# Products of ones at TensorE's waits between the stages of a four-layer transformer

## The diff under test

A helper issues a number of products of `ones` by itself into 128 columns of a bank that the next real instruction is about to fill. It is called at the places below, with a fixed count for each: before the transpositions of a half (`TURN_GAP`, by stage, half and tile), before the routing products (`ROUTE_GAP`, by layer and half), before two key projections of layer 1 (`KEY_GAP`), before the first scores (`SCORE_GAP`, by layer), at three places of layer 2, and before the ranking products of layer 3 (`RANK_GAP`). `TILE_GAP` and the score count of layer 3 are zero. Nothing reads what the products write.

```diff
+TURN_GAP = {("f0", 1, 3): 7, ("a1", 0, 0): 3, ("f1", 1, 3): 15, ("a2", 1, 0): 2, ("f2", 0, 0): 5, ("f2", 1, 0): 2, ("a3", 1, 0): 17}
+ROUTE_GAP = {(0, 1): 3, (1, 1): 4, (2, 0): 5, (2, 1): 4, (3, 1): 3}
+KEY_GAP = {(-1, 1): 7, (0, 1): 6}
+SCORE_GAP = {0: 17, 1: 8, 3: 0}
+RANK_GAP = (7, 5)
+TILE_GAP = 0
...
+        def keep_busy(block, times):
+
+            for _ in range(times):
+                nc.tensor.matmul(block, ones[:, :], ones[:, :], start=True, stop=True)
+
         def turn_tensor(pe, st, c_, src):
             use = uses["turn", st, c_]
             bank = fill(pe, use)
             for t in range(4):
+                keep_busy(bank[:, t * S:(t + 1) * S], TURN_GAP.get((st, c_, t), 0))
                 pe.wait_ge(sem(f"out_{st}"), 4 * c_ + t + 1)
...
             if c_ == 0 or n == 3:
                 fill(pe, use)
+            keep_busy(P[use[0]][:, 256:384], ROUTE_GAP.get((n, c_), 0))
             after(pe, uses["turn", f"f{n}", c_])
...
                 use = m.use("F", f, b)
+                if n == 1 and (b, f) in KEY_GAP:
+                    keep_busy(fill(pe, uses["turn", "a1", 1])[:, 0:128], KEY_GAP[b, f])
                 bank = fill(pe, use)
...
                         if g == 0:
-
+                            if b == 0:
+                                keep_busy(bank[:, 0:128], SCORE_GAP[n])
                             projected(pe, b, False)
...
                 bank = fill(pe, uses["sim", c_])
+                keep_busy(bank[:, 384:512], 3)
                 after(pe, uses["turn", "a2", c_])
...
             bank = fill(pe, uses["bT"])
+            keep_busy(bank[:, 128:256], 4)
             pe.wait_ge(sem("token_weights"), 1)
...
             bank = fill(pe, use)
+            keep_busy(bank[:, 256:384], RANK_GAP[h])
             pe.wait_ge(sem("chosen3"), h + 1)
...
                 bank = fill(pe, use)
+                if i == 0:
+                    keep_busy(bank[:, 0:128], TILE_GAP)
                 tile_arrived(pe, i)
```

## What the kernel has to compute

```python
    x = x + jnp.tanh(g_xattn[0]) * _L0_xattn_ref(_layernorm(x, axis=-1), ctx_1024, ctx_1024, ..., mask_BxSxS2_ik0)
    x = x + jnp.tanh(g_ffn[0]) * _L0_ffn_ref(_layernorm(x, axis=-1), ...)      # top 2 of 8, with a capacity
    x = x + jnp.tanh(g_xattn[1]) * _L1_xattn_ref(_layernorm(x, axis=-1), ctx_1024, ...)
    x = x + jnp.tanh(g_ffn[1]) * _L1_ffn_ref(_layernorm(x, axis=-1), ...)      # top 2 of 8
    x = x + jnp.tanh(g_xattn[2]) * _L2_xattn_ref(_layernorm(x, axis=-1), ctx_1024, ...)
    x = x + jnp.tanh(g_ffn[2]) * _L2_ffn_ref(_layernorm(x, axis=-1), ...)      # top 2 of 8
    x = x + jnp.tanh(g_xattn[3]) * _L3_xattn_ref(_layernorm(x, axis=-1), ctx_1024, ctx_1024, mask_BxS2_if1, ...)
    x = x + jnp.tanh(g_ffn[3]) * _L3_ffn_ref(_layernorm(x, axis=-1), ...)      # the best of 8
```

```python
    Sim = (encoder_hc @ w1)[:, :, None] + (decoder_hq @ w2)[:, None, :] + jnp.einsum('bid,bjd->bij', encoder_hc * w3, decoder_hq) + b_sim[0]
    A = jax.nn.softmax(Sim, axis=2)
    hq_hat = jnp.einsum('bij,bjd->bid', A, decoder_hq)
    Batt = jax.nn.softmax(jnp.max(Sim, axis=2), axis=1)
    hc_bar = jnp.einsum('bi,bid->bd', Batt, encoder_hc)[:, None, :]
    hc_hat = jnp.broadcast_to(hc_bar, encoder_hc.shape)
    feats = jnp.concatenate([encoder_hc, hq_hat, encoder_hc * hq_hat, encoder_hc * hc_hat], axis=-1)
    hcq = feats @ W_qv + b_qv
```

## Where the time went without the edit

| | |
|---|---|
| median of three runs | 697.94 us (697.85 to 698.07) |
| the profiled execution's own time | 699.11 us |
| its span | 697.4 us |
| its mean granted TensorE clock | 0.916 |
| TensorE busy | 592.8 us (85%) |
| VectorE busy | 393.8 us (56%) |
| ScalarE busy | 327.0 us (47%) |
| share of TensorE in the chain that ended last | 60% |

### Profiler output for the unedited kernel

One profiled execution on the slowest core, in us unless ns is written; L12 is line 12 of the kernel. 1 busy time (PEld: TensorE's weight loads), 2 busy tenths in 40 slices (PEclk: granted clock), 3 DMA queues, 4 the chain that ended last, 5 costly groups with the idle time before them and its releaser, 6 DMA issues.

```text
span 697.4 us, 12844 instructions
## 1 busy us (share of the span) xinstructions
PE 592.8 (85%) x4255; PEld 496.4 (71%) x4255; DVE 393.8 (56%) x1289; ACT 327.0 (47%) x1042; POOL 169.5 (24%) x206
## 2 busy tenths in 40 slices
PE   5589999889879999986999887999997788875396
PEld 4457777669767877765998775999987455544395
DVE  4798888636666766685334656111124566686032
ACT  1267667830045554533443113444342799960274
POOL 6644344100030000113122103211201322234144
PEclk9999999989999999977999977999999799975599
DMA  7300000030099300000116000011000000001452
GB/s 225 82 1 1 3 1 1 1 121 30 16 204 234 74 1 1 1 1 0 32 41 211 28 1 0 32 31 60 31 16 0 1 1 1 1 1 38 129 188 80
DMA packets 33404, 33.55 MB, mean 48 GB/s; under 512 B 8128, under 2 KB 26940, under 8 KB 33349
## 3 DMA queue, kind: packets, MB, share of 16 engines
q1 hardware_dynamic: 31013, 29.17, 15.7%
q10 hardware_dynamic: 1472, 2.10, 1.0%
q0 software_dynamic: 864, 1.59, 0.7%
HBM read 22.54 MB, written 10.76 MB: 48 GB/s over the span
## 4 chain that ended last, share of the span: by engine, by line
PE 60%; DVE 19%; ACT 9%; POOL 4%; issue 3%; DMA 3%; SPq 0%; POOLq 0%; ACTq 0%; DVEq 0%
PE bank L1243 15%; PE bank L735 6%; ACT pr L969 5%; PE bank L772 4%; PE bank L710 4%; PE bank L1223 3%; PE bank L1224 3%; PE bank L1225 3%; PE bank L787 3%; DVE rope L847 3%; PE bank L780 3%; DVE rope L850 2%; DVE stats L515 2%; PE bank L718 2%; DVE pr L871 2%
## 5 line engine op out<-in xcount | busy, mean ns | idle before, releaser
L1401 DVE SCALAR_TENSOR_TENSOR x<-bank,r_cb,x 128x128 f32<-128x128 f32 x192 | 54.1, 344 | 115.8 <-PE bank L1243 115.4
L969 ACT ACTIVATE pr<-sc,mx 128x77 f32<-128x77 f32 x256 | 88.4, 349 | 24.6 <-DVE mx L891 24.6
L530 POOL TENSOR_TENSOR rstd<-ve,exponent 128x1 f32<-128x1 f32 (+1 forms) x50 | 32.3, 646 | 276.8 <-DVE ve L520 274.0
L979 ACT ACTIVATE pT<-bank 77x512 f32<-77x512 f32 x96 | 56.3, 586 | 34.5 <-PE bank L780 34.2
L780 PE MATMUL bank<-ident,pr 128*77 128x128 f32 x384 | 61.7, 286 | 5.8 <-DVE pr L871 5.6
L1310 ACT ACTIVATE hT<-bank,spare 128x512 f32<-128x512 f32 x64 | 42.5, 691 | 49.5 <-PE bank L1225 49.5
L1243 PEld LDWEIGHTS bank<-we,hT 128*128 128x128 f32 x512 | 61.6, 197 | 1.9 <-DMA we<-in_L_experts 0.6
L780 PEld LDWEIGHTS bank<-ident,pr 128*77 128x77 f32 x384 | 47.7, 155 | 21.2 <-issue 17.5
L1243 PE MATMUL bank<-we,hT 128*128 128x128 f32 x512 | 61.9, 280 | 0.4 <-DMA we<-in_L_experts 0.4
L1243 PEld LDWEIGHTS bank<-spare,hT 128*128 128x128 f32 x512 | 59.5, 192 | 1.2
L1243 PE MATMUL bank<-spare,hT 128*128 128x128 f32 x512 | 59.5, 275 | 0.0
(11 more groups left out here) (262 smaller groups left out, 1215.8 us busy)
## 6 DMA issues: line engine op xcount, KB each, us to landing
sent<-far SPq DMA_DIRECT2D x1, 8514.0 KB, 40.3
spare<-in_L_experts SPq DMA_DIRECT2D x16, 256.0 KB, 2.8
hT<-in_L_experts SPq DMA_DIRECT2D x15, 256.0 KB, 2.9
we<-in_L_experts SPq DMA_DIRECT2D x24, 128.0 KB, 2.1
wide_weights<-in_L_experts SPq DMA_DIRECT2D x1, 2048.0 KB, 10.3
pairs<-sent SPq DMA_DIRECT2D x8, 129.0 KB, 3.1
wide_weights<-in_L_xattn_w_kv ACTq DMA_DIRECT2D x2, 512.0 KB, 6.1
qT<-sent SPq DMA_DIRECT2D x6, 129.0 KB, 2.5
```

The lines of the kernel that those rows point to most:

```text
L969: last = nc.scalar.activation(pr[:, g, i, :], sc[:, g, i, :], ACT.Exp, bias=mx[:, g, i:i + 1], accum_out=total[:, g, i:i + 1])
L979: nc.scalar.activation(pT[g][:, :, :], bank[0:K, :].rearrange("p (h t) -> p h t", h=G), ACT.Copy)\
L1401: last = v.scalar_tensor_tensor(x[:, tile, :], bank[:, t * D:(t + 1) * D], s3["cb"][:, tile, bass.ds(2 * i + j, 1)], x[:, tile, :], ALU.mu ...
```

## Timing with the edit

Change in run time: -0.51%.

The changed kernel takes 697.73 us (median of 20 runs, 19 of them between 692.49 and 700.68), the kernel before 701.29 us beside it. The ratio is 0.9949, with a 95% interval from 0.9927 to 0.9972: faster by 0.5%, 3.6 us, where 12 us were forecast.

A forecast was written before the change was run, and what follows sets the result against it. It took the chain to be slowed by TensorE at half clock behind waits: 13 us of gain less 1 us of overrun, 12 us in sum, gives 686 us, between 677 and 696.

The forecast's parts named there:

- 7.5 us at half clock there: Second feed-forward, behind a place with fillers: 7.5 us of chain work at half clock, 1.87 us of it routing products.
- two terms of the sum: For the whole kernel: 13 us gained from a higher clock, less 1 us of overrun, 12 us in sum.
- 13 us of gain: Chain work behind fillers: 44 us at half clock could give back 22; a little over half, 13 us, was counted on.
- The cost of the added products: About 130 products, 29 us in all, nearly all inside waits; 1 us of overrun expected on the chain.
- 29 us of products inside waits: About 130 added products of about 0.22 us each at full clock, nearly all said to lie inside waits.
- the only waits it named: TensorE's waits for normalized tokens: 14.3 us in sum, the longest 4.4 us.
- The 44 us at half clock behind a place with products: Chain work in scores, feed-forwards, similarity, sum and features, last attention and ranking: 44 us that could give back 22.
- The strongest way to the other side: Fillers don't hold the clock, take 0.44 us each, outlast two waits by 2.8 and 3.1 us: about 704 us; slower 0.06.

## Afterwards

### Why the prediction was right and wrong

Right was the direction and the mechanism. TensorE's granted clock fell to 1.2 GHz, half its other level of 2.4, behind waits, and the work behind them ran at half speed. Products of ones in such a wait kept it at 2.4 GHz: from 312 to 340 us the mean granted clock was 1.00 in all six traces with products ahead of the experts of layer 1, and 0.82 and 0.84 in the two without. The main cause of the measured 0.5% is this: the mean granted clock rose from 0.916 to 0.938, so 31 us less were spent at half clock (117 to 86). With only the 15 and 4 products in the one wait ahead of the experts of layer 1, the work from there to the end of that stage took 3.7 us less, and the kernel took 697.01 us, a ratio of 0.9973. The forecast had said that 7.5 us at half clock there would give back half of it, 3.75.

The size was wrong, 12 us against 3.6, and two terms of the sum carry that: the cost of the products, and above all the gain. Even without the four groups of products that cost most, the kernel was 0.65% to 0.8% faster than the one before, 4.6 to 5.5 us, where 13 us of gain had been forecast.

- *The cost of the added products, put at 1 us.* In the profiled trace it is about 5.5: 1.8 us at the first scores of layer 1, 1.5 at the first routing products of layer 2, 0.7 at the token weights, 0.9 and 0.6 at the two rankings. The forecast put nearly all of 29 us of products inside waits, and the only waits it named summed to 14.3 us (the longest 4.4); the wait at each single place it did not give. At three of these five places the products did not stand in a wait: between the last transposition and the first scores of layer 1 nothing is waited for at all; at the routing of layer 2 the wait is that for the bank, 1.27 us, and the products stood behind it; before the token weights TensorE came late itself. At the ranking there is a wait of 1.7 us, and the seven products took 3.2 us, because the clock was already low. Without these four groups the kernel took 693.11 us (ratio 0.9921) and, beside the changed kernel, 695.56 against 696.97. The intervals overlap, but both comparisons put their net cost nearer 1 to 2 us than 5.5: they also buy some clock. Alone, they left the time where it was (ratio 1.0017, from 0.9996 to 1.0039) at a median clock of 0.922 against 0.9175.
- *The 44 us at half clock behind a place with products, of which 13 were to come back.* Half of the 44 us gave nothing in the profiled trace: the weighted sum and the features of layer 2 (8.9 us; the sum took 3.56 us before and after), the third feed-forward (6.9) and the ranking (6.9) stayed at half clock; a dip of 17.0 us stands there now from 396 to 413 us. The other half gave about 7.8 us: 1.1 at the first scores, 1.7 in the first feed-forward, 3.7 in the second, 0.7 at the similarity, 0.6 in the last attention. Together with 1.6 us from a dip near 376 us that is missing for no reason that the trace shows, 9.4 us were gained.

What remains after 5.5 us of overrun, and some 3 us from dips that fell in other places than before (one at 204 to 210 us that the kernel before did not have took 0.9 us), is 1.0 us at the first tile; the tiles take another 0.9 us of it, where one load of tokens landed only after 4.16 us. The medians say 3.6 us, because the traced execution of the kernel before was 2.2 us faster than its median (699.11 against 701.29) and that of the changed kernel 1.3 us slower (699.03 against 697.73). One trace holds one pattern of dips, and no kernel keeps one: a second trace of the changed kernel gained 1.9 us between the statistics and the logits of layer 2, where the first lost 3.0.

The runs give a second estimate, without the trace. Among 19 executions of the changed kernel each us more at half clock goes with 0.27 us more of span, among 28 of the kernel before with 0.28, and among another 23 of them with 0.39. At 0.3, the 31 us are worth about 9 us, which is an estimate, and agrees with the 9.4 us counted in the trace; the medians kept 3.6 of it.

That half-clock time costs less than half of itself fits with TensorE waiting in part of it, or VectorE or ScalarE setting the pace; how it divides was not measured. The Trainium skill, page "TensorE: Matmul & The Clock Gate", puts the penalty at the throttled time times one less the clock's ratio, in its table of terms. By that the 31 us would be worth 15.5 us, an estimate by the page; the runs show 3.6 us net of what the products delay, and a slope of 0.27 to 0.39 in place of 0.5.

The strongest way to the other side (the products don't hold the clock, run at half speed and outlast their waits) did happen, at two places: in the ranking seven products took 3.2 us and five 2.5, and before the token weights four took 1.9, all at half clock.

What was done too quickly: for every group the forecast should have looked up which wait stands directly behind it, and whether TensorE had waited there. Two rows of TensorE's timeline per place would have shown three of the five costly places.

Open is why the clock falls in one execution and holds in another at the same place, as it does in layer 2, and what the ranking would need. Without the four costly groups, but with 12 products in the waits of layer 2 that had none and the five of the routing ahead of the bank's wait, the kernel took 693.62 us, ratio 0.9892 (0.9849 to 0.9934). That is the lowest ratio measured, in six runs and not clear of its neighbours', and dips of 10.2 and 6.8 us are still there.

### What to carry to other kernels

Idle-time filler on TensorE has to stand ahead of the wait that really ends last, the one for a bank included, and be shorter than that wait even at half clock; elsewhere it is delay, which only the clock that it wins can pay back. Count the gain from the work on the chain directly behind the wait, at its own durations at either clock, and not from all the time at the lower clock. Where only some waits of a stage are filled, the clock may fall at the next empty one: that was seen once, in one trace, and not tested by itself. And compare traces of several executions before a single dip is put down to a change.

### What the runs showed of the hardware

- The clock also fell behind short waits, in stretches that have several: in the changed kernel waits of 1.02 and 0.67 us around two transpositions came just before the fall at 396 us, and one of 1.27 us shortly before the fall at 420 us.
- The clock can stay at 1.2 GHz while TensorE is busy for whole slices: through the weighted sum and most of the feature products it stood at 0.50 from 396 to 413 us, with 2.00 us busy in the 2.00 us from 408 us on.
- The weighted sum's products of a single column took 3.56 us for 16 records at half clock, 0.22 us each. That is as long as a record of 128 columns there (the seven products of ones: 14 records in 3.19 us, 0.23 us each). At full clock, in the trace with only the four costly groups added to the kernel before, the sum's 16 records took 1.92 us, 0.12 us each.
